# Moving the second normalisation, the gate, the routing and the row scatter into the second attention's tile loop, and letting the experts accumulate weighted rows into the output

## The edit

Each tile of the second attention is normalised by VectorE as soon as its token rows are finished (the reciprocal root by a bit trick and three steps of Newton's method, not by ScalarE's Sqrt). TensorE turns the row, computes the gate and the running counts per expert; VectorE picks the two experts, their places and shares; GpSimd scatters the row, which now carries its experts, shares and token number, to two places of a list that has a region of 4096 rows for each expert. The list is therefore 34816 rows of 260 numbers, where it was 9984 of 256, and is zero-filled as before. The token rows go straight to the output. After the attention only the tables that say which rows a slot has are made; the first slot's weights (always those of expert 0) are loaded and split during the last tiles. The experts' results get their bias, are weighted by the row's share, and are added to the output by indirect transfers that accumulate, two of 128 rows for each slot; rows of no token go to 256 spare rows. One of the eight pieces of a slot's weights is subtracted by VectorE instead of GpSimd. The stages that normalise and route and that combine are gone.

```diff
+ROW = C + 4
+R_FIRST, R_DIFF, R_SECOND, R_TOK = C, C + 1, C + 2, C + 3
+SLOT_ROWS = NE * S + S // 2
...
-    x_slots = nc.dram_tensor("x_slots", (NS * SLOT, C), F32, kind="Internal").ap()
-    y_slots = nc.dram_tensor("y_slots", (NS * SLOT, C), F32, kind="Internal").ap()
+    x_slots = nc.dram_tensor("x_slots", (SLOT_ROWS, ROW), F32, kind="Internal").ap()
...
-        norm_and_route(nc, ctx, ps, big, cst, eps, weight, position, slot_expert, wg, bg, b2, x_slots, tok_scr, load_weights)
-        experts(nc, ctx, ps, big, ident, slot_expert, b1, x_slots, y_slots, e_parts, h_parts, x_parts, w_loaded, load_weights)
-        combine(nc, ctx, big, weight, position, y_slots, out)
+        attention_1(nc, ctx, ps, big, extra, cst, row, gate, q1_scr, tok_scr, q_parts, k_parts, v_parts, w_parts, wg, bg, x_slots, out,
+                    e_parts, weight_part, load_weights, w_loaded, w_hi_ready, w_split)
+        slot_tables(nc, ctx, ps, big, cst, gate, owner, slot_expert, slot_base)
...
+    FILLS = 26
...
+                sp.dma_start(out[bass.ds(n * P, P), :], tok[b]).then_inc(tok_stored[b], 16)
...
+            def scatter(n):
+                pool.wait_ge(row_ready, n + 1)
+                pool.sem_inc(pool_passed, 1)
+                for a in range(2):
+                    pool.indirect_dma_start(out=x_slots, out_offset=bass.IndirectOffsetOnAxis(ap=pos[:, a:a + 1], axis=0),
+                                            in_=row[:, :], in_offset=None).then_inc(row_free, 16)
...
+                if last is not None:
+                    scatter(last)
+                    pool.wait_ge(row_free, last * 32 + 32)
+                    pool.sem_inc(row_taken, 1)
...
+            for n in range(HC):
+                raw, hi, lo = weight_part(e_parts[0], n)
+                pool.wait_ge(w_hi_ready, n + 1)
+                nc.gpsimd.tensor_tensor(out=lo, in0=raw, in1=hi.bitcast(F32), op=ALU.subtract).then_inc(w_split, 1)
+            scatter(TT - 1)
...
+            def turn_norm(n):
+                pe.wait_ge(norm_ready, n + 1)
+                if not isinstance(n, int) or n > 0:
+                    pe.wait_ge(place_step, n * PLACE_STEPS + (4 - PLACE_STEPS))
+                for k in range(KC):
+                    last = nc.tensor.transpose(PS_N[:, P * k:P * k + P], row[:, P * k:P * k + P], ident)
+                last.then_inc(norm_turned, 1)
+            def gate_logits(n):
+                pe.wait_ge(norm_copied, n + 1)
+                for k in range(KC):
+                    last = nc.tensor.matmul(PS_G, normT[:, k, :], wg_t[:, k, :], start=(k == 0), stop=(k == KC - 1))
+                last.then_inc(logits_ready, 1)
+            def places(n):
+                pe.wait_ge(hits_ready, n + 1)
+                nc.tensor.matmul(PS_C, before_me, hits, start=True, stop=False)
+                nc.tensor.matmul(PS_C, ones, hsum, start=False, stop=True).then_inc(prefix_ready, 1)
...
+                    if c == LAG and prev is not None and next_turns:
+                        gate_logits(prev)
...
+                            pe.wait_ge(gate_step, prev * GATE_STEPS + 1)
...
+                if prev is not None and next_turns:
+                    pe.wait_ge(fails_step, n + 2)
+                    places(prev)
...
+                    if c == CH - 1 and scores_too:
+                        turn_norm(n)
...
+            def normalise(n, b):
+                ch = Chain(dve, ln_step, n * LN_STEPS + 1)
+                dve.wait_ge(o_done, n + 3)
+                ch.link(nc.vector.bn_stats(stats, tok[b]))
+                pass_waits()
+                ch.link(nc.vector.bn_aggr(mv, stats))
+                ch.link(nc.vector.tensor_scalar(var, mv[:, 1:2], LN_EPS, None, op0=ALU.add))
+                ch.link(nc.vector.tensor_scalar(rstd.bitcast(I32), var.bitcast(I32), 1, 0x7FFFFFFF,
+                                                op0=ALU.logical_shift_right, op1=ALU.bitwise_xor))
+                ch.link(nc.vector.tensor_scalar(rstd, rstd, ROOT_SCALE, None, op0=ALU.mult))
+                for _ in range(ROOT_STEPS):
+                    ch.link(nc.vector.scalar_tensor_tensor(out=root, in0=rstd, scalar=rstd, in1=var, op0=ALU.mult, op1=ALU.mult))
+                    ch.link(nc.vector.tensor_scalar(root, root, -0.5, 1.5, op0=ALU.mult, op1=ALU.add))
+                    ch.link(nc.vector.tensor_tensor(out=rstd, in0=rstd, in1=root, op=ALU.mult))
+                dve.wait_ge(row_taken, n + 1)
+                nc.vector.tensor_scalar(row[:, 0:C], tok[b], mv[:, 0:1], rstd, op0=ALU.subtract, op1=ALU.mult).then_inc(norm_ready, 1)
+                ch.step(nc.vector.tensor_scalar(row[:, R_TOK:R_TOK + 1], row[:, R_TOK:R_TOK + 1], float(P), None, op0=ALU.add))
...
+            def route(n):
+                ch = Chain(dve, gate_step, n * GATE_STEPS)
+                dve.wait_ge(logits_ready, n + 1)
+                ch.link(nc.vector.tensor_tensor(out=logit, in0=PS_G, in1=bg_t, op=ALU.add))
+                pass_waits()
+                ch.link(nc.vector.max(best, logit))
+                pass_waits()
+                ch.step(nc.vector.max_index(where, best, logit))
+                nc.vector.tensor_tensor(out=diff, in0=best[:, 1:2], in1=best[:, 0:1], op=ALU.subtract).then_inc(diff_ready, 1)
+                ch.wait()
+                ch.link(nc.vector.tensor_copy(wheref, where[:, 0:2]))
+                ch.step(nc.vector.tensor_scalar(hit[0], iota, wheref[:, 0:1], None, op0=ALU.is_equal))
+                ch.link(nc.vector.tensor_scalar(hit[1], iota, wheref[:, 1:2], None, op0=ALU.is_equal))
+                assert ch.n == GATE_STEPS
+                dve.wait_ge(place_step, n * PLACE_STEPS + 1)
+                nc.vector.tensor_tensor(out=hits, in0=hit[0], in1=hit[1], op=ALU.add).then_inc(hits_ready, 1)
...
+            def place(n):
+                ch = Chain(dve, place_step, n * PLACE_STEPS + 1)
+                dve.wait_ge(prefix_ready, n + 1)
+                for a in range(2):
+                    ch.step(nc.vector.scalar_tensor_tensor(out=picked[a], in0=PS_C, scalar=1.0, in1=hit[a], op0=ALU.mult, op1=ALU.mult,
+                                                           accum_out=posf[:, a:a + 1]))
+                dve.wait_ge(ratio_ready, n + 1)
+                ch.link(nc.vector.tensor_scalar(both, ratio, 1.0, None, op0=ALU.add))
+                ch.step(nc.vector.reciprocal(first, both))
+                ch.step(nc.vector.tensor_tensor(out=hsum, in0=hsum, in1=hits, op=ALU.add))
+                ch.step(nc.vector.tensor_copy(pos, posf))
+                ch.link(nc.vector.tensor_copy(row[:, R_FIRST:R_FIRST + 1], wheref[:, 0:1]))
+                ch.link(nc.vector.tensor_tensor(out=row[:, R_SECOND:R_SECOND + 1], in0=ratio, in1=first, op=ALU.mult))
+                assert ch.n == PLACE_STEPS
+                nc.vector.tensor_tensor(out=row[:, R_DIFF:R_DIFF + 1], in0=first, in1=row[:, R_SECOND:R_SECOND + 1],
+                                        op=ALU.subtract).then_inc(row_ready, 1)
...
+                    take_top(n + 2, b, {CH // 2: lambda: finish_tile(n, b, r * 16 + 16)})
+                    route(n)
                     weigh(n + 2, b)
+                    place(n)
...
+            ch.link(nc.vector.tensor_scalar(region, cst[:, C_IOTA:C_IOTA + NE], float(S), None, op0=ALU.mult))
+            dve.wait_ge(counted, 1)
+            ch.link(nc.vector.tensor_tensor(out=count, in0=ps[:, 7, 0:NE], in1=region, op=ALU.subtract))
+            ch.link(nc.vector.tensor_tensor(out=needs, in0=count.unsqueeze(2).to_broadcast([P, NE, NK]),
...
+    DVE_PIECE = 3
+    POOL_PIECES = [n for n in range(PIECES) if n != DVE_PIECE]
...
+                sp.wait_ge(w_split, s * (PIECES - 1) + PIECES)
+                sp.wait_ge(w_split_dve, s)
+                e = expert(bass.ds(s + 2, 1))
+                load_weights(sp, e, b)
                 sp.wait_ge(x_turned, s + 1)
-                load_x(s + 2, b)
+                sp.wait_ge(decoded, s + 1)
+                load_x(bass.ds(s + 2, 1), b)
                 sp.wait_ge(h_done, s * HC + HC)
-                load_b1(e, b)
-            def store(s, b):
                 sp.wait_ge(o_copied, s + 2)
-                sp.dma_start(y_slots[bass.ds(s * SLOT, SLOT), :].rearrange("(t p) c -> p t c", p=P),
-                             yr[b].rearrange("p (t c) -> p t c", c=C)).then_inc(stored[b], 16)
-            for b in range(2):
-                sp.sem_inc(stored[b], 16)
-                load_x(b, b)
-                load_b1(sp.value_load(slot_expert[0:1, b:b + 1], min_val=0, max_val=NE - 1), b)
+                load_b(e, b)
...
+            load_x(slice(0, 1), 0)
+            e = expert(slice(1, 2))
+            load_weights(sp, e, 1)
+            load_b(slice(0, 1), 0)
+            load_x(slice(1, 2), 1)
+            load_b(e, 1)
...
+            def second_parts(s, b, last=None):
+                for i, n in enumerate(POOL_PIECES):
+                    raw, hi, lo = weight_part(e_parts[b], n)
```

(106 more changed lines are left out.)

365 lines of the change are left out of this document (159 added, 206 removed).

## The computation

```python
x = x + conv_attention(group_norm(x))              # 8 heads, 4096 x 4096 softmax
t = to_tokens(x)                                   # 4096 x 256
# second attention: of each token's 4096 scores only the 32 largest count
n = layer_norm(t); q, k, v = n @ Wq + bq, n @ Wk + bk, n @ Wv + bv
vals, idx = top_k(q @ k.T, 32)
t = t + sum_k softmax(vals)[k] * v[idx[k]]
# experts: 8 of them, hidden width 1024, two per token
xf = layer_norm(t)
w, i = top_k(xf @ Wg + bg, 2); w = softmax(w)
t = t + sum_e w_e * (gelu(xf @ W1[e] + b1[e]) @ W2[e] + b2[e])
```

## Where the time went without the edit

| | |
|---|---|
| time, median of 3 | 3178.62 us (3178.25 to 3180.15) |
| the profiled execution | 3179.8 us, its span 3178.0 us |
| busy PE, PEld | 2838.4 us (89%), 1707.6 us (54%) |
| busy DVE, ACT, POOL | 2216.3 us (70%), 2008.6 us (63%), 960.9 us (30%) |
| granted TensorE clock, mean | 0.949 |

### One profiled run, no edit

How to read it: one execution, slowest core, us unless ns; L and a number is a source line. 1 busy time by engine, 2 the same in 40 slices (tenths; PEclk the granted TensorE clock), 3 DMA queues, 4 the chain that set the end, 5 groups by cost and what they waited for, 6 DMA issues and landing times. The chain is left out here.

```text
span 3178.0 us, 55721 instructions
## 1 busy us (share of the span) xinstructions
PE 2838.4 (89%) x18084; PEld 1707.6 (54%) x18084; DVE 2216.3 (70%) x4322; ACT 2008.6 (63%) x2771; POOL 960.9 (30%) x834
## 2 busy tenths in 40 slices
PE   6889999999999999978799999999997629999980
PEld 2412222222222222234688888888887529999980
DVE  7758888788888888865766666666665317676763
ACT  1279998998899999940266666666664126665640
POOL 2200000000000000000144444444442368788866
PEclk9989999999999999999899999999997559999995
DMA  2250101010100100013000000000001236666644
GB/s 107 67 182 1 28 1 28 1 28 1 28 21 7 28 1 1 1 57 119 9 16 15 13 13 13 15 15 15 15 15 60 103 100 224 202 218 209 215 135 149
DMA packets 139684, 196.74 MB, mean 62 GB/s; under 512 B 15096, under 2 KB 120848, under 8 KB 136464
## 3 DMA queue, kind: packets, MB, share of 16 engines
q1 hardware_dynamic: 133136, 177.41, 17.6%
q0 software_dynamic: 6400, 17.44, 1.7%
HBM read 140.81 MB, written 54.00 MB: 61 GB/s over the span
## 5 line engine op out<-in xcount | busy, mean ns | idle before, releaser
L473 ACT ACTIVATE big<-ps,big 128x1024 f32<-128x1024 f32 x1024 | 1067.9, 1127 | 114.4 <-PE ps L571 114.4
L571 PE MATMUL ps<-big 128*128 128x512 f16 x2048 | 559.0, 384 | 16.7 <-DMA big<-qk_scr 12.9
L584 PE MATMUL ps<-big 128*32 128x512 f32 x4096 | 546.1, 605 | 20.2 <-ACT big L461 20.2
L528 DVE TENSOR_TENSOR big<-big 128x1024 f32<-128x1024 f32 x320 | 393.1, 1228 | 193.6 <-ACT big L473 172.8
L571 PEld LDWEIGHTS ps<-big 128*128 128x128 f16 x2048 | 146.9, 98 | 654.9 <-ACT big L473 427.0
L962 POOL TENSOR_TENSOR w_parts<-extra,w_parts 128x512 fp32r<-128x512 f32 x256 | 343.2, 1341 | 479.9 <-ACT w_parts L1086 479.8
L1469 POOL TENSOR_TENSOR e_parts<-big,e_parts 128x512 fp32r<-128x512 f32 x312 | 392.4, 1296 | 97.1 <-ACT e_parts L1541 97.1
L530 DVE TENSOR_TENSOR big<-big 128x1024 f32<-128x1024 f32 x320 | 397.0, 1241 | 11.0
L437 POOL COPY big<-big 128x512 f32 (+1 forms) x16 | 9.8, 613 | 1202.7 <-DVE big L511 1202.7
L1070 ACT ACTIVATE big<-ps 128x512 f32<-128x512 f32 x256 | 153.2, 598 | 340.5 <-PE ps L989 336.4
L1133 DVE MAX8 extra<-big 128x8 f32<-128x128 f32 x1024 | 217.0, 278 | 183.5 <-ACT big L1070 183.5
(11 more groups left out here) (179 smaller groups left out, 5455.7 us busy)
## 6 DMA issues: line engine op xcount, KB each, us to landing
big<-w_in SPq DMA_DIRECT2D x78, 1024.0 KB, 7.4
big<-qk_scr SPq DMA_DIRECT2D x64, 256.0 KB, 6.4
x_slots<-big SPq DMA_DIRECT2D x8, 1248.0 KB, 26.9
big<-x_slots SPq DMA_DIRECT2D x39, 256.0 KB, 7.6
y_slots<-big SPq DMA_DIRECT2D x39, 256.0 KB, 2.2
qk_scr<-big SPq DMA_DIRECT2D x64, 128.0 KB, 1.9
big<-x_in SPq DMA_DIRECT2D x8, 512.0 KB, 8.0
big<-xT_in SPq DMA_DIRECT2D x4, 1024.0 KB, 10.1
```

Of the source, the lines that this page charges most:

```text
L473: nc.scalar.activation(probs[:, g % RING_P, 2 * (u % 2):2 * (u % 2) + 2, :], ps[:, at:at + 2, :], ACT.Exp, bias=bound[hb]).then_inc(exp_do ...
L528: nc.vector.tensor_tensor(out=tmp[g % 2], in0=a, in1=b, op=ALU.add).then_inc(sum_done, 1)
L571: last = nc.tensor.matmul(ps[:, at + a, :], kst[hb][:, P * k:P * k + P], qst[hb][:, 2048 * half + 512 * (u // (2 * GROUPS)):][:, 0:512], s ...
L584: last = nc.tensor.matmul(ps[32 * j:32 * j + 32, PS_O, :], vh[hb][:, 4 * r + j, :], probs[:, g % RING_P, j, :], start=(r == 0), stop=(r == ...
```

## Forecast, written ahead of the run

TensorE was taken to bound the attention's loop and GpSimd the experts, with exposed chains between them and at the end. The terms -137 - 83 + 46 + 47 + 10 gave -117 us, so 3062 us, range 3005 to 3120.

## Measured

Slower: a run takes 2.2% more time than it did.

| | before | after |
|---|---|---|
| time, median | 3178.56 us | 3249.48 us (3248.61 to 3253.84, 4 runs) |
| ratio | | 1.0225, 95% interval 1.0207 to 1.0243 |
| span of the profiled execution | 3178.0 us | 3252.0 us |

A forecast was written before the change was run, and what follows sets the result against it.

The forecast's parts named there:

- The gap between attention and experts: Between the attention's last value matmuls and the experts' start: some 177 us were to shrink to 40, saving 137 us.
- another 10 to be lost at the first slots: Start of the experts: the second slot's late weights were to add about 10 us.
- The end: After the experts: without 64 gathers only the last accumulating stores, about 8 us, were to remain, saving 83 us.
- VectorE's 7 us more per tile: Attention loop: about 35 small operations raise VectorE from 18 to 25 us of a tile's 27 or 28, off the path.
- some 0.5 us of waits: Attention loop: waits added per tile, which with the six small matmuls were to cost 46 us over 32 tiles.
- forecast 0.95: Attention loop: six small added matmuls per tile, about 0.95 us at the mean matmul time of 0.155 us.
- One-column operations were priced at 164 ns: VectorE's new chain in the attention loop: price of a one-column operation, within some 7 us more per tile.
- one piece less and two issues of 1.25 us each: Experts, GpSimd: one weight piece goes to VectorE, two indirect issues come; +1.2 us per slot, 47 us over 39 slots.
- GpSimd's queue did set the pace: Experts: GpSimd sets the pace, eight pieces taking 10.4 us of a 12.3 us slot, the rest lag to its first piece.
- The 1.3 us that the forecast took off for the moved piece: Experts: the weight piece moved from GpSimd to VectorE, priced at 1296 ns, within the +1.2 us per slot.
- The strongest way to the other side: Attention loop: VectorE's 7 us wholly in series with TensorE, 32 times 7 instead of 46 us, about 3240 us; slower 0.05.

## Review

### Why the prediction was wrong

The main cause: the change took a late stage of 133 us and a last stage of 80 us away, as forecast, but it put serial work into the queues of two engines that TensorE waits for in the two loops. A tile of the attention became 5.33 us longer, 3.9 of them by a chain of small VectorE operations and the lower clock behind the wait for it, 1.4 by six added matmuls; two accumulating transfers that GpSimd issues made a slot of the experts 3.06 us longer. That is 171 us and 116 us, together 287 against 213. Without nine operations of the chain the kernel took 95 us less, without the two transfers 114 us less.

**What was right.** The gap between attention and experts was forecast to shrink by 137 us and another 10 to be lost at the first slots; it shrank by 133. The end was to lose 83 us and lost 80. Both were chains with nothing beside them, and their rows told their whole cost.

**The step that failed in the attention: VectorE's 7 us more per tile were put off the path, with some 0.5 us of waits.** The forecast summed VectorE's load (25 us of a tile's 27 or 28) and took a load below the tile's period for one that nobody waits for. The load came out as forecast, 25.8 us a tile (478.74 us of 600, 18.6 tiles). But a tile's row is made by one chain of dependent operations, and two things stand behind it in order: TensorE's turn of the row, ahead of the last score chunk, and, in VectorE's own queue, the second half of the next top-32 search. A tile grew by 5.33 us, from 26.95 to 32.28. The parts: 3.07 us of TensorE's idle time (65.9 us of 600 against 10.5, at 18.6 and 22.3 tiles; 52.9 of the 65.9 end with the normalised row), 1.40 us for the six added matmuls at full clock (without the Newton steps, where the clock was 1.00, TensorE was busy for 27.88 us per tile, 26.48 before; forecast 0.95; in the trace the six are ten records of 0.24 to 0.29 us), and the remaining 0.85 us as TensorE's work took longer at the lower clock that followed a wait (0.59 for 4.2 us after an idle time of 3.58; 0.96 in the mean). That the chain's length and place are the cause is shown by two runs: without the three Newton steps, nine one-column operations fewer, the kernel took 3154.93 us, 95 us less than the changed one (90 in the attention, by the profiled executions), and the tile fell to 29.34 us; the nine would cost 3 x (0.22 + 0.15 + 0.16) = 1.6 us by their time when free, and their absence saved 2.9. With the turn of the row moved into the next tile and no work taken away it took 3198.81 us, 51 us less, and then TensorE waited at the count behind the top-32 search instead, 29.8 us of 600 where it had been 7.4. What of the 5.3 us is due to the turn and what to the search was not separated further.

**The second half of that step: a small operation's price was taken from a place without a rival.** One-column operations were priced at 164 ns. Those of the new chain that read two tensors from SBUF took 501 and 514 ns in the mean, 0.16 to 0.22 us in a gap of GpSimd's work and up to 1.3 us beside it, when they ended with GpSimd's operation; the one-tensor operation between them always took 0.15. With the same arithmetic written as operations on one tensor with per-partition scalars the kernel took 3201.44 us, 48 us less; the chain became 1.58 us shorter, the tile 1.66. So 48 us of the loss come from this waiting in six operations of a tile alone. The Trainium skill states it, in "SBUF — State Buffer", section "Who interferes with whom": a VectorE instruction with two SBUF inputs contends with a GpSimd instruction that reads SBUF, and whoever comes second blocks. The trace agrees, with the numbers above. The forecast never asked how many of the chain's operands lie in SBUF, nor what GpSimd does at that time.

**The step that failed in the experts: one piece less and two issues of 1.25 us each, +1.2 us per slot.** With the issues in it GpSimd's queue did set the pace, as the forecast had it: TensorE waited 49.9 us of 380 for GpSimd's weight pieces. A slot grew by 3.06 us, from 12.34 to 15.41. With the two accumulating transfers left out, and all of VectorE's added work kept, a slot took 12.22 us and the kernel 3135.86 us, 114 us less than the changed one. Some 10 of these 114 lie behind the last slot. The run's profiled execution lies 15 us below its median; going by the median, the transfers cost the slots some 103 us of the 116, an estimate. GpSimd's timeline shows where: 3.4 us for two, from the first one's start to the second one's end, with no wait for earlier transfers among them. The mis-sized term is the issue: it was priced from the gathers of the last stage, 0.95 us and 0.3 behind it, 2.5 for two; the accumulating form took 1.55 us or more each, also where VectorE was idle.

The 1.3 us that the forecast took off for the moved piece came out smaller too. GpSimd's seven pieces took 5.58 and some 3.75 us in one slot, 9.3 us in all, where eight had taken 261.8/26 = 10.1. The sum of the slot by rows: 3.4 us of issues and 0.2 us of idle time ahead of them, 0.8 us less for the pieces, and 0.3 us more idle time before the first one (64.8/25 = 2.6 us, 60.0/26 = 2.3 before).

That GpSimd's queue sets the pace held fully only behind the change. The experts' window before, and TensorE's wait there for GpSimd's pieces (total, times, longest):

```profile
2720.00:3050.00 330.00, 326.50 (x2669) 321.16 (x2668) 233.75 (x507) 208.53 (x439) 269.57 (x215) 1.00 0.64 214
```

```profile
PE ps L1482 <- POOL e_parts L1469: 0.2, 1, 0.2
```

TensorE was busy for 326.5 of 330 us and waited 0.2 us for GpSimd, so the two engines were level. It did not spoil the forecast's sum, but it bounds what relief of GpSimd can win: without the transfers, with seven pieces where there had been eight, TensorE was busy for 329.4 of 330 us and a slot took 12.22 us, hardly less than the 12.34 before.

**What was not settled.** Moving the two issues behind the slot's last piece, into GpSimd's idle time, was expected to win 75 to 100 us and won 8 (3241.31 us). In 16 of the 38 slots VectorE's own weight piece, an operation on two tensors, then stood for 6.2 to 6.4 us behind five of GpSimd's that followed each other without a gap, and TensorE waited for what came behind it; one such slot took 18.5 us, the one before it 12.27. So the experts have a second limit close behind the first. Whether the 4.2 us that VectorE's first decoding operation takes would matter by itself was not settled by a run of its own: rewritten for one tensor, the wait moved on to a cast and the time stayed at 3250.25 us. TensorE's waits speak against it: 2.5 us of 380 for VectorE.

**The strongest way to the other side** that the forecast named, VectorE's 7 us per tile in series and 3240 us, lay close in time to the 3249 measured, but got a chance of 0.05. That it came so close is luck. Its condition was half met: of 7 us some 4 became waits and low clock. It had 32 x 7 = 224 us for the attention, where 171 were measured, and kept 47 us for the experts, where it was 116.

### What to carry to other kernels

Work that moves from an exposed stage into a loop is free only if nobody waits in order for its last operation: list the readers of a chain's result in each engine's queue, and compare the chain's length with the time until they come to it, before comparing loads. Price small VectorE operations beside a busy GpSimd by their operands: with two tensors in SBUF they can cost GpSimd's whole operation, and with one column and per-partition scalars they did not. What an engine that sets a loop's pace is asked to issue is paid in full, at the price of that very form of transfer. And taking work off an engine wins time only down to the next engine's load: here TensorE stood at 12.2 us a slot.

### What was not expected of the hardware

- In the experts a waiting operation of VectorE could wait for a whole run of GpSimd's operations and not for one of them: 3.5 or 4.9 us behind the three pieces that follow the issues, 6.33 us behind five. In these runs each piece's record starts some 0.6 us before the one ahead of it is over. Two of the three pieces in the timeline of GpSimd after:

```profile
2912.20 1.87 POOL L1550 TENSOR_TENSOR e_parts<-big,e_parts 128x512 fp32r<-128x512 f32 x1
2913.45 3.05 POOL L1550 TENSOR_TENSOR e_parts<-big,e_parts 128x512 fp32r<-128x512 f32 x2
```

  Where the records overlapped by only 0.03 us, or each piece waited for ScalarE first as in the attention, VectorE came through between two: without the transfers its weight piece took 0.68 us in the midst of GpSimd's seven, and the GpSimd piece beside it 1.81 us instead of 1.29. The waits of 4.9 us began while the second issue still ran, 0.57 us before the first piece's record. An issue with no piece behind it did not hold a two-tensor operation of two columns (0.16 us in five cases, in the run with the issues behind the last piece). In the Trainium skill, "SBUF — State Buffer", section "Who interferes with whom", the other side blocks until the instruction that came first is finished; here the measurement says longer.
- An accumulating indirect transfer of 128 rows of 1 KB took GpSimd 1.55 us to issue (up to 1.83), a plain indirect scatter of 128 rows of 1040 bytes in the same kernel 0.98 us, and a gather before the change 0.95 us. The Trainium skill says in "DMA: Bandwidth & Descriptors", section "SWDGE vs HWDGE vs iDMA", that accumulating in a transfer is for those issued from GpSimd only. No run here tried another engine.
- A tensor_scalar of 256 columns in SBUF waits like the two-tensor operations (0.41 us free, 1.24 to 1.43 beside GpSimd); one of a single column did not in 57 cases (154 ns in the mean), nor did those with per-partition scalars (0.21 to 0.28 us in every case).
